# A layer normalisation loop whose statistics no longer wait for the next tile's load

## The diff under test

The statistics of tile j wait for the load of tile j alone; the wait for the load of tile j+1 is taken out. Nothing else differs.

```diff
                     e.wait_ge(sXA.h, 16 * (j // 2 + 2))
                 else:
                     e.wait_ge(sXB.h, 16 * ((j + 1) // 2))
-                if j + 1 <= NTILE:
-                    if (j + 1) % 2 == 0:
-                        e.wait_ge(sXA.h, 16 * ((j + 1) // 2 + 2))
-                    else:
-                        e.wait_ge(sXB.h, 16 * ((j + 2) // 2))
                 sb0 = 48 * jc
                 ins = None
                 for c in range(8):
```

## The computation

```python
def reference(...):
    xn = layernorm(x)                       # rows of 4096
    c  = conv1d(xn, conv_w) + conv_b        # width 3, 4096 -> 3*1024
    q, k, v = split(c, 3)                   # then per-head projections wq, wk, wv
    p  = softmax(causal(q @ k.T / 8))       # blocks of 128 tokens, 16 heads of 64
    s  = ((p @ v) @ wo + bo) @ proj_w + proj_b
    logits = xn @ router_weight.T           # 64 experts, softmax, top 8
    g  = silu(xn * sum(top8) + w_top8 @ expert_bias)
    return x + s * g
```

## Baseline

| what | value |
|---|---|
| time, median of 3 runs | 2011.65 us (2009.17 to 2015.33) |
| the profiled execution's own time | 2015.95 us |
| span of its slowest core (core 2) | 2014.4 us |
| spans of the other cores | 1992.4 to 2013.4 us |
| TensorE busy | 1527.9 us, 76% of the span |
| VectorE busy | 477.0 us, 24% |
| convolution matmuls (L585) | 1003.0 us busy, 50% of the chain that ended last |
| DMA of x in the chain that ended last | 9% |

### Profiler output for the unedited kernel

The page is one execution under the profiler, slowest core; times in us unless marked ns, Lnnn a source line. Parts: engine busy times, 40 slices in busy tenths (PEclk is TensorE's granted clock), DMA queues, the critical chain, the costliest instruction groups (busy, mean ns, idle before and its releaser), DMA issues.

```text
span 2014.4 us, 17829 instructions; the slowest of 8 cores (1992.4 to 2014.4 us)
## 1 busy us (share of the span) xinstructions
PE 1527.9 (76%) x7416; PEld 722.7 (36%) x7416; DVE 477.0 (24%) x791; ACT 273.0 (14%) x315; POOL 185.4 (9%) x165
## 2 busy tenths in 40 slices
PE   0122233999999999999999999998664764589883
PEld 0122231444444444444444444443332442323221
DVE  1545562000000000000000000000245245158876
ACT  0000002000000000000000000029623223101111
POOL 0000000111111111111111111100000000012212
PEclk9865665999999999999999999999855555598786
DMA  5556443666666666666666666662200000925444
GB/s 129 114 137 135 126 77 45 80 74 74 77 80 74 74 76 80 74 74 76 80 75 73 76 80 75 74 104 42 42 1 1 0 1 8 167 87 156 132 131 167
DMA packets 230566, 163.56 MB, mean 81 GB/s; under 512 B 74563, under 2 KB 222147, under 8 KB 226243
## 3 DMA queue, kind: packets, MB, share of 16 engines
q0 software_dynamic: 155360, 92.97, 36.6%
q1 hardware_dynamic: 75126, 69.44, 12.9%
HBM read 220.62 MB, written 16.78 MB: 118 GB/s over the span
## 4 chain that ended last, share of the span: by engine, by line
PE 61%; DVE 15%; DMA 10%; ACT 5%; issue 4%; SPq 2%; another core or an unknown queue 1%; DVEq 0%; POOLq 0%; ACTq 0%
PE pCv L585 50%; DMA AL<-x 9%; PE pWO L862 5%; DVE tStat L305 2%; ACT AL L647 2%; PE pPr L916 2%; DVE AL L740 1%; DVE AL L965 1%; DVE AL L970 1%; PE pQ L669 1%; DVE AL L383 1%; DVE AL L379 1%; SPq L399 1%; DVE tRs L732 1%; DVE AL L362 1%
## 5 line engine op out<-in xcount | busy, mean ns | idle before, releaser
L585 PE MATMUL pCv<-AL 128*128 128x512 bf16 x4608 | 1003.0, 380 | 8.9 <-DMA AL<-cw 8.9
L585 PEld LDWEIGHTS pCv<-AL 128*128 128x128 bf16 x4608 | 449.9, 98 | 561.7 <-issue 12.4
L718 DVE TENSOR_REDUCE tSc<-pS 128x1 f32<-128x512 f32 x32 | 22.1, 691 | 1240.9 <-PE pS L711 1232.0
L427 PE MATMUL pLgT<-AL 128*64 128x128 bf16 x768 | 60.5, 258 | 235.1 <-DMA AL<-AL 235.1
L531 POOL DMA_DIRECT2D AL<-cw x144 | 125.9, 875 | 1186.4 <-PE pCv L585 852.3
L916 PE MATMUL pPr<-AL 128*128 128x512 bf16 x512 | 143.8, 432 | 41.9 <-DVE AL L965 23.7
L600 ACT ACTIVATE AL<-pCv,tCbT 128x512 bf16<-128x512 f32 x48 | 29.0, 687 | 889.2 <-PE pCv L585 889.2
L427 PEld LDWEIGHTS pLgT<-AL 128*64 128x64 bf16 x768 | 59.5, 138 | 236.0 <-issue 236.0
L862 PE MATMUL pWO<-AL 64*128 64x256 bf16 x512 | 109.8, 415 | 6.0 <-DVE AL L791 6.0
L752 PE MATMUL pPT<-tI,AL 128*128 128x128 bf16 x128 | 18.7, 300 | 110.6 <-DVE AL L740 110.6
L916 PEld LDWEIGHTS pPr<-AL 128*128 128x128 bf16 x512 | 49.4, 106 | 130.2 <-issue 94.2
(11 more groups left out here) (82 smaller groups left out, 721.3 us busy)
## 6 DMA issues: line engine op xcount, KB each, us to landing
AL<-cw POOLq DMA_DIRECT2D x144, 512.0 KB, 6.1
AL<-x SPq DMA_DIRECT2D x16, 2048.0 KB, 16.4
out<-AL SPq DMA_DIRECT2D x8, 2048.0 KB, 9.4
AL<-pw POOLq DMA_DIRECT2D x1, 8192.0 KB, 56.4
AL<-wq POOLq DMA_DIRECT2D x1, 2048.0 KB, 19.5
AL<-wk POOLq DMA_DIRECT2D x1, 2048.0 KB, 15.8
AL<-wv POOLq DMA_DIRECT2D x1, 2048.0 KB, 16.0
AL<-wo POOLq DMA_DIRECT2D x1, 2048.0 KB, 18.0
```

The lines of the kernel that those rows point to most:

```text
L427: ins = e.matmul(p_lgT[:, 128 * j:128 * j + 128], lhsT_t[:, 64 * dcc:64 * dcc + 64], src_[:, o:o + 128], start=(j % 4 == 0 and p == 0 and ...
L585: ins = e.matmul(p_cv[:, 512 * (bs + 2 * sub + hf): 512 * (bs + 2 * sub + hf) + 512], lhsT, xnTh[:, o:o + 512], start=(step == 0), stop=(s ...
```

## A guess before measuring

The prediction took VectorE, with the load it waits for, to set the first stage's pace. Seven waits of 79.4 us plus some 8 us of the first, about 87 us, less some 4 us given back, made 1928 us, range 1919 to 1948.

## On the chip

The kernel now needs 4.2% less time.

| | before | after |
|---|---|---|
| median of 10 runs | 2012.44 us | 1930.58 us |
| ratio after / before, 95% interval | | 0.9579 [0.9562, 0.9596] |
| span in the profile, slowest core | 2014.4 us (core 2) | 1925.2 us (core 3) |
| spans of all cores | 1992.4 to 2014.4 us | 1914.5 to 1925.2 us |

The ratio is worth 84.7 us of 2012.44 us, which makes 1927.7 us. The medians stand over all ten runs, while this ratio, and the times and ratios of the experiments, leave out runs in which one die had a lower clock.

What follows compares the result with a forecast made beforehand.

Steps and rivals of the forecast that it cites:

- The main cause: First stage: each tile idles VectorE 11.71 us for the next tile's load; without that wait, the period falls from 31.3 to 19.6 us.
- The seven later waits: VectorE's waits for loads in the first stage, after the first of eight: 79.4 us in all, which should vanish.
- The wait ahead of tile 0: VectorE's first wait, 21.58 us, shortened by about one load of two, some 8 us, as tile 0 no longer awaits tile 1.
- The give-back of 4 us: First-stage DMA queue, busy up to 19 us a tile: transposes queue behind a load, hiB and loB free later; some 4 us lost.
- The rival of 27.1 us a tile (1976 us): First-stage load (9.1 us) and four transposes (4.5 us each) run one behind another, leaving some 35 us gain; no separate chance given.

## Review

### Why the prediction was right

It forecast 1928 us; the ratio 0.9579 [0.9562, 0.9596] of 2012.44 us is 1927.7 us.

- **The main cause, as forecast:** before the change VectorE held each tile back until the load of the tile after it had landed, a load that SyncE issues only once the previous tile is finished, so that loading never overlapped VectorE's work. Without that wait the tile period falls from about 31 to 19.54 us, and VectorE's time waiting for loads from 101.0 to 15.4 us. These 85.6 us are the gain: the convolution begins 85.3 us earlier, and what follows it keeps its length within 4 us. In the mean of the eight cores it is 84.4 us of waits and 84.3 us for the convolution, beside the 84.7 us of the ratio. With the wait put back at three tiles alone, 11.66, 11.31 and 11.21 us of idle time came back there and nowhere else, and 36 to 39 us of time.
- **The seven later waits, forecast at 79.4 us, are gone entirely.** The Trainium skill, "DMA: Bandwidth & Descriptors", section "Rules for kernel authors", advises to issue a DMA early and to wait for its semaphore late; the kernel before issued early and waited a tile too soon, and this trace agrees with the rule, by these 79.4 us.
- **The wait ahead of tile 0, forecast to shorten by some 8 us, shortened by less.** It fell by 6.2 us between the two profiled cores and by 5.7 us in the mean of the eight, from 20.3 to 14.6 us; with the wait put back at tile 0 alone that mean was 5.3 us longer again. The step that was too simple: tile 0's load was priced as half of two loads in a row, but the second adds only 5 to 6 us to the first.
- **The give-back of 4 us did not come.** It was taken off because the queue, busy up to 19 us a tile, would nearly fill the new period of 19.6 us, but no wait for a transpose appeared. The step that failed was to read busy time as work that fills the queue. With one more load of 0.94 MB a tile the DMA share was 1.05 to 1.08 and a tile still took 19.54 us; only with two did VectorE wait, at 23 us a tile. With 4.2 us less VectorE work a tile, the unchanged transfers ran at 17.0 us a tile. So the queue needs at most 17.0 us for a tile, 2.5 us less than VectorE.
- **That the forecast came within a microsecond is luck.** The 2 us too many for the first wait and the 4 us taken off for nothing pull in opposite directions. Without the give-back it would have been 1924 us, and with the first wait sized right and the give-back kept 1931 us; both lie within 4 us of the result, so the forecast as such doesn't rest on luck.
- **The rival of 27.1 us a tile (1976 us)**, a load and four transposes one behind the other, fails: a tile took 19.54 us, and 17.0 us with less VectorE work, so they overlap. Times from issue to landing, 9.1 and 4.5 us, can't be added when several are under way.
- **Left open:** with the low part of half the columns left out of seven tiles, the convolution started 21 us earlier than after the change in the mean of the eight cores, but the kernel took 15 us less; the interval of the ratio is some 5 us to either side, so no run here shows whether anything behind the stage grew.

### What to carry to other kernels

When a wait for a load ends an engine's idle time, look which tile's load it is and where it was issued: a wait for a buffer that the coming work doesn't read turns two buffers into one, and costs what is left of that load at every tile. The new period is the larger of the engine's own chain (here 19.5 us) and what the transfers need (here at most 17.0 us). Neither busy share nor landing times added up gave the second; a run with less work on the engine, or with more transfers, did.

### What the runs showed of the hardware

In these runs the DMA share was no measure of room. It read 0.92 to 1.01 at about 215 GB/s with the change and 1.05 to 1.08 with a load more a tile, both without a wait; it read 1.03 to 1.04 where two loads more held VectorE up, and 1.09 to 1.12 where VectorE, with less work, waited for loads. The rate tells a little more. In tiles in which VectorE waited for the queue it was mostly 235 to 273 GB/s, and 200 in the last tile with two loads more; the change at 215 GB/s lies below most of that. But one load more reached 248 to 283 GB/s over six tiles without a wait, each load of x landing some 7 us before its tile, so no single rate marks the limit here. The Trainium skill, "Perfetto Trace Analysis", section "Identifying the Most-Contended Engine", calls DMA occupancy misleading with 16 engines and advises to judge by HBM utilization, a rate of bytes, instead; these runs agree on the occupancy, and on the rate only as far as said.

A transfer already in the queue also lengthens the issue of the next one: a transpose of a high part took SyncE 1.3 to 2.6 us before the change and up to 11.3 us with two loads more a tile.
